# Linear attention's output projection in turns with the second FFN's norm, and four changes beside it

## The diff under test

- **Hand-over.** The last 8 output tiles of linear attention are issued in turns with the transposes of FFN 1's norm; VectorE's additions and statistics are ordered the same way.
- **Norm staging.** Normalized tiles go into four buffers instead of two; VectorE copies all of the transposed tiles, where ScalarE copied every second one. The statistics get places of their own.
- **Gate passes.** Each of the two gate passes is split in halves of 8 tiles; three of the four halves lie at three places of slot 0.
- **Last head's sums.** In the last four slots GpSimd adds the even tiles of exponentials and VectorE the odd ones, and a last addition joins them.
- **Linear attention.** The product of queries and inverse sums moves in VectorE's order behind the first eviction of values.
- **Loads.** The odd tiles of x from the ninth on are issued earlier; the gates go through DRAM in a layout in which one slot's rows are contiguous.

```diff
 def slot_groups(n):                      # slot 0
-            if t2 == 3:
-                placed.append((t2, ("og",)))
-            if 8 <= t2 < 12:
-                placed.append((t2, ("gt", t2 - 8)))
+            if t2 in (1, 4, 9):
+                placed.append((t2, ("gate", (t2 > 1) * 1, (t2 != 4) * 1)))
+            if t2 in (8, 9, 13, 14):
+                placed.append((t2, ("gt", (8, 9, 13, 14).index(t2))))
...
-        LNT = VH
+        LNT = (VH[:, 0:1024], VH[:, 1024:2048], EXPT, CTXH)
...
 # GpSimd
             def add_exponentials(f, n, t2):
                 r = SL(f, n) * NT + t2
                 acc = DEN[n % 2][:, 0:512]
+                step = 1 if n < SPLIT else 2
+                if t2 % step:
+                    return
                 gp.wait_ge(S.es, r + 1)
-                if t2 == 1:
+                if t2 == step:
...
-                    S.den.on(gp.e.tensor_tensor(acc, ES(r - 1), ES(r), ALU.add))
+                    S.den.on(gp.e.tensor_tensor(acc, ES(r - step), ES(r), ALU.add))
...
 # TensorE
             def ffn(f):
                 for i in range(NT):
+                    if f == 1 and i < 8:
+                        output_tile(i + 8)
                     norm_tile(2 * f, i)
...
+            def output_tile(i):
+                if i == 4:
+                    squares(NU - 1)
+                for dh in range(2):
+                    output_job(i, dh)
...
-                for i in range(NT):
-                    if i == 4:
-                        squares(NU - 1)
-                    for dh in range(2):
-                        output_job(i, dh)
+                for i in range(8):
+                    output_tile(i)
...
 # ScalarE
             def normalize_tile(ln, i):
                 act.wait_ge(S.ln_nmr, ln * 4 + i // 4 + 1)
-                act.wait_ge(S.ln_tp, ln * NT + i - 1)
+                act.wait_ge(S.ln_tp, ln * NT + (i - 3 if i > 3 else 0))
...
-            def place_tile(ln, i):
-                act.wait_ge(S.ln_tp, ln * NT + i + 1)
-                dst = XN.ap().rearrange("p (c t) -> p c t", c=ND)[:, :, i * 128:(i + 1) * 128]
-                S.ln_xn1.on(act.e.copy(dst, PBB[1].ap().rearrange("p (c q) -> p c q", c=ND)))
...
-            def sigmoid(f, half):
-                act.wait_ge(S.sel_ev, f * 4 + 4)
-                logits = U1[:, half * 1024:(half + 1) * 1024]
+            def sigmoid(f, k):
+                act.wait_ge(S.sel_ev, f * 4 + 2 * k + 2)
+                logits = U1[:, :].rearrange("p (s x) -> p s x", s=2)[:, :, k * 512:(k + 1) * 512]
...
 # VectorE
             def layernorm(ln):
                 for i in range(4):
+                    if ln == 2:
+                        add_tile(i + 4)
                     statistics(ln, i)
                 variance(ln, 0)
                 shift(ln, 0)
                 for g in range(4):
                     for k in range(4):
+                        if ln == 2 and g < 2:
+                            add_tile(4 * g + 8 + k)
                         if g < 3:
                             statistics(ln, 4 * g + 4 + k)
-                        if k % 2:
-                            place_tile(ln, 4 * g + k - 1)
+                        place_tile(ln, 4 * g + k)
...
+            def add_odd(f, n, t2):
+                r = SL(f, n) * NT + t2
+                dve.wait_ge(S.es, r + 1)
+                if t2 == 3:
+                    dve.wait_ge(S.dn_ps, SL(f, n) - 1)
+                    S.odd.on(v.tensor_tensor(ODD(n), ES(r - 2), ES(r), ALU.add))
+                else:
+                    dve.wait_ge(S.odd, odd_count(f, n, t2) - 1)
+                    S.odd.on(v.tensor_tensor(ODD(n), ODD(n), ES(r), ALU.add))
+
+            def join_sums(f, n):
+                dve.wait_ge(S.den, den_count(f, n, 14))
+                dve.wait_ge(S.odd, odd_count(f, n, 15))
+                S.odd.on(v.tensor_tensor(ODD(n), ODD(n), DEN[n % 2][:, 0:512], ALU.add))
...
             def ffn(f):
                 layernorm(2 * f)
-                gates(f, 0)
+                gates(f, 0, 0)
                 for g in lead_groups():
                     group(f, g)
-                for n in range(NSL):
+                for n in range(SPLIT):
                     for _, g in slot_groups(n):
                         group(f, g)
+                for n in range(SPLIT, NSL):
+                    placed = slot_groups(n)
+                    for t2 in range(NT):
+                        for at, g in placed:
+                            if at == t2:
+                                group(f, g)
+                        if t2 % 2 and t2 > 1:
+                            add_odd(f, n, t2)
+                        if n > SPLIT and 4 <= t2 < 8:
+                            gate_context(t2 - 4)
+                    join_sums(f, n)
...
                     state_copy(u, 2)
-                    if more:
-                        for z in range(2):
-                            normalize_query(u + 1, z)
                     state_copy(u, 3)
...
                     if more:
-                        for g in range(2):
-                            evict_values(u + 1, g)
+                        evict_values(u + 1, 0)
+                        for z in range(2):
+                            normalize_query(u + 1, z)
+                        evict_values(u + 1, 1)
```

More of the change, by code:

```diff
@@ L63 @@
     "gt_ps", "gt_ev", "qk_ps", "qk_ev", "qk0_ev", "v_ps", "vacc", "vh", "s_ps", "es", "ctx_ps",
-    "den", "dn_ps", "lden", "rden", "cs", "gctx", "o_ps", "o_ev",
+    "den", "odd", "dn_ps", "lden", "rden", "cs", "gctx", "o_ps", "o_ev",
     "g1_ps", "g1_ev", "kp_ps", "qp_ps", "vp_ps", "gp_ps", "pq_ev", "vev",
@@ L105 @@
 NSL = H * 4
+SPLIT = NSL - 4
 def prologue_groups(g):
@@ L176, in bank_numbers @@
                   + list(final_groups())):
-        if group[0] not in ("ctx", "og"):
+        if group[0] not in ("ctx", "gate"):
             banks[group] = len(banks) % 4
@@ L253, in build_program @@
          S.gt_ps, S.gt_ev, S.qk_ps, S.qk_ev, S.qk0_ev, S.v_ps, S.vacc, S.vh, S.s_ps, S.es, S.ctx_ps,
-         S.den, S.dn_ps, S.lden, S.rden, S.cs, S.gctx, S.o_ps, S.o_ev,
+         S.den, S.odd, S.dn_ps, S.lden, S.rden, S.cs, S.gctx, S.o_ps, S.o_ev,
          S.g1_ps, S.g1_ev, S.kp_ps, S.qp_ps, S.vp_ps, S.gp_ps, S.pq_ev, S.vev,
@@ L377, in CARRY @@
             return LNS[:, z:z + 1]
+        MV = VACC[:, 0:32]
+        NMR = VACC[:, 32:48]
+        RSTD = VACC[:, 48:64]
+        STATS = (VACC[:, 64:76], VACC[:, 76:88])
         GNWS = LNS[:, 8:16]
@@ L431, in UZ, with den_count, odd_count, ODD @@
             return u * 2 + z
+        def den_count(f, n, t2):
+            done = f * (SPLIT * 15 + (NSL - SPLIT) * 7)
+            if n < SPLIT:
+                return done + n * 15 + t2
+            return done + SPLIT * 15 + (n - SPLIT) * 7 + t2 // 2
+        def odd_count(f, n, t2):
+            return (f * (NSL - SPLIT) + n - SPLIT) * 8 + (t2 - 1) // 2
+        def ODD(n):
+            return KH[:, (n % 2) * 1024:(n % 2 + 1) * 1024].bitcast(F32)
+        def wait_summed(engine, f, n, t2):
+            if n < 0:
+                engine.wait_ge(S.den, den_count(f - 1, NSL, 0))
+            elif n < SPLIT or t2 % 2 == 0:
+                engine.wait_ge(S.den, den_count(f, n, max(1 + n // SPLIT, t2)))
+            else:
+                engine.wait_ge(S.odd, odd_count(f, n, max(3, t2)))
         def sp_program(e):
@@ L443, in sp_program @@
             for p in range(len(P.all)):
-                if p == P.last(("qk", 0, 0)):
+                if p == P.last(("fsel", 0)):
                     for i in range(9, NT, 2):
@@ L600, in denominators @@
                 pe.wait_ge(S.const_in, 5)
-                pe.wait_ge(S.den, SL(f, n) * 15 + 15)
+                if n < SPLIT:
+                    pe.wait_ge(S.den, den_count(f, n, 15))
+                else:
+                    pe.wait_ge(S.odd, odd_count(f, n + 1, 1))
                 pe.wait_bank(freed, b)
-                S.dn_ps.on(mm(PSB[b], ONESF[:, :], DEN[n % 2][:, 0:512], True, True))
+                total = DEN[n % 2][:, 0:512] if n < SPLIT else ODD(n)
+                S.dn_ps.on(mm(PSB[b], ONESF[:, :], total, True, True))
                 freed[b] = (S.lden, SL(f, n) + 1)
@@ L909, in spread_gates @@
                 act.wait_ge(S.gctx, SL(f, n) * 4)
-                rows = gsc.ap()[f * 64 + h * 8:f * 64 + (h + 1) * 8, q4 * 512:(q4 + 1) * 512]
-                S.gbc.on(act.e.dma_start(GBC.rearrange("p (x t) -> p x t", x=E), rows.partition_broadcast(128)))
+                row = (f * 4 + q4) * 64 + h * 8
+                run = gsc.ap()[row:row + 8, :].rearrange("x t -> (x t)")
+                S.gbc.on(act.e.dma_start(GBC, run.partition_broadcast(128)))
             def ffn(f):
@@ L915, in ffn @@
                     deviation(2 * f, g)
-                    if g > 1:
+                    normalize_tile(2 * f, 4 * g)
+                    normalize_tile(2 * f, 4 * g + 1)
+                    if g == 3 or (f, g) == (0, 2):
```

(76 more changed lines are left out.)

82 lines of the change are left out of this document (34 added, 48 removed).

## The program it belongs to

```python
x = x + 0.5 * ffn(layernorm(x))        # FFN 0
x = x + linear_attention(layernorm(x))
x = x + 0.5 * ffn(layernorm(x))        # FFN 1

def ffn(x):
    # gate: sigmoid of 64 logits, the best 2 of 8 experts per head, normalized
    gate_v, gate_o = get_sel_gate(x, sel_v_w), get_sel_gate(x, sel_o_w)
    q, k = x @ q_w, x @ k_w
    xv = einsum('bsd,hedp->bshep', x, v_w)
    v = einsum('bshep,bshe->bhsp', xv, gate_v)
    att = softmax(q @ k.T * SCALE)
    ctx = einsum('bhqk,bhkp->bqhp', att, v)
    weighted = ctx[:, :, :, None, :] * gate_o[..., None]
    return einsum('bshep,hepd->bsd', weighted, o_w)

def linear_attention(x):
    q, k, v = silu(x @ Wq), x @ Wk, x @ Wv
    z = cumlogsumexp(k); k = exp(k - z)
    o = scan(S = exp(g) * S + k v; o = q S)      # chunks of 128 tokens
    gate = x @ Wg1 @ Wg2
    o = o * rsqrt(mean(o * o) + EPS) * g_norm_weight * silu(gate)
    return o @ Wo
```

## The kernel as it stood

| | before |
|---|---|
| time, median of 3 runs (lowest to highest) | 3201.72 us (3187.41 to 3660.14) |
| the profiled execution's own time | 3187.7 us |
| its span | 3186.2 us |
| TensorE busy | 2906.3 us (91%) |
| VectorE busy | 1754.6 us (55%) |
| GpSimd busy | 1552.5 us (49%) |
| ScalarE busy | 942.3 us (30%) |

### Profiler output for the unedited kernel

How to read it: one execution, slowest core, us unless ns; L and a number is a source line. 1 busy time by engine, 2 the same in 40 slices (tenths; PEclk the granted TensorE clock), 3 DMA queues, 4 the chain that set the end, 5 groups by cost and what they waited for, 6 DMA issues and landing times.

```text
span 3186.2 us, 49750 instructions; the slowest of 8 cores (3164.8 to 3186.2 us)
## 1 busy us (share of the span) xinstructions
PE 2906.3 (91%) x14168; PEld 1359.8 (43%) x14168; DVE 1754.6 (55%) x3853; ACT 942.3 (30%) x1513; POOL 1552.5 (49%) x1612
## 2 busy tenths in 40 slices
PE   4799999999999999767888778999999999999987
PEld 3344444444444444324555443444444444444433
DVE  3764656565656565345666557456555555555544
ACT  4122222222222222325555131222222222222232
POOL 1355656565656555740110114565656565656464
PEclk9899999999999999888999889999999999999999
DMA  6142434343444323430121103353444343424144
GB/s 194 56 120 77 93 80 93 80 94 82 92 82 93 82 59 63 107 83 1 41 58 36 53 28 92 94 96 77 97 77 96 80 93 80 94 79 87 36 78 132
DMA packets 205160, 257.68 MB, mean 81 GB/s; under 512 B 12768, under 2 KB 132192, under 8 KB 204896
## 3 DMA queue, kind: packets, MB, share of 16 engines
q1 hardware_dynamic: 133088, 173.06, 20.2%
q10 hardware_dynamic: 71808, 81.44, 15.3%
HBM read 245.54 MB, written 8.91 MB: 80 GB/s over the span
## 4 chain that ended last, share of the span: by engine, by line
PE 71%; DVE 10%; issue 7%; DMA 6%; ACT 4%; POOL 2%; DVEq 0%; ACTq 0%; SPq 0%; POOLq 0%
PE psp L536 59%; PE psb L536 6%; PE pbb L536 5%; DMA STG<-fo 3%; DVE ARN L1128 3%; DVE VACC L1113 2%; PE pbb L543 1%; DVE U L1169 1%; ACT VH L851 1%; DVE CTXN L1122 1%; DMA STG<-fk_t 1%; POOL SC L496 1%; DMA STG<-fq_t 1%; DVE VH L1182 1%; ACT L963 1%
## 5 line engine op out<-in xcount | busy, mean ns | idle before, releaser
L1137 DVE SCALAR_TENSOR_TENSOR X<-psp,X 128x512 f32<-128x512 f32 x512 | 352.2, 688 | 633.6 <-PE psp L536 633.2
L931 ACT ACTIVATE CTXH<-psb 128x512 bf16<-128x512 f32 x512 | 304.9, 597 | 1039.6 <-PE psb L536 928.7
L931 ACT ACTIVATE EXPT<-psb 128x512 bf16<-128x512 f32 x512 | 305.4, 597 | 828.6 <-PE psb L536 723.8
L536 PE MATMUL psp<-WB,ARN 128*128 128x512 bf16 x1792 | 424.8, 384 | 22.4 <-DVE ARN L1128 14.6
L536 PE MATMUL psp<-WA,XN 128*128 128x512 bf16 (+1 forms) x2048 | 420.3, 355 | 18.6 <-DVE VACC L1113 18.6
L496 POOL TENSOR_TENSOR SCR<-SCR,CTXH 128x512 f32<-128x512 f32 x256 | 315.4, 1232 | 221.4 <-ACT CTXH L931 216.6
L1113 DVE SCALAR_TENSOR_TENSOR VACC<-psp,GTM,VACC 128x128 f32<-128x128 f32 x1536 | 419.8, 341 | 3.2 <-DVE VACC L1113 2.4
L536 PE MATMUL psp<-ARN 128*128 128x512 bf16 x1536 | 375.4, 390 | 21.3 <-DVE ARN L1128 13.5
L496 POOL TENSOR_TENSOR SC<-SC,CTXH 128x512 f32<-128x512 f32 x256 | 310.2, 1212 | 123.0 <-ACT CTXH L931 115.4
L1110 DVE TENSOR_SCALAR VACC<-psp,GTM 128x128 f32<-128x128 f32 x512 | 173.9, 347 | 355.3 <-PE psp L536 341.8
L456 POOL CAST WA<-STG 128x512 bf16<-128x512 f32 x208 | 142.6, 688 | 435.4 <-PE psp L536 270.8
(11 more groups left out here) (123 smaller groups left out, 3118.6 us busy)
## 6 DMA issues: line engine op xcount, KB each, us to landing
STG<-fv SPq DMA_DIRECT2D x256, 256.0 KB, 2.8
STG<-fo SPq DMA_DIRECT2D x256, 256.0 KB, 2.9
ARN<-gsc ACTq DMA_DIRECT2D x64, 1024.0 KB, 13.5
STG<-fq_t SPq DMA_DIRECT2D x32, 256.0 KB, 4.7
STG<-fk_t SPq DMA_DIRECT2D x32, 256.0 KB, 2.8
y<-X ACTq DMA_DIRECT2D x16, 512.0 KB, 7.9
X<-x ACTq DMA_DIRECT2D x10, 512.0 KB, 16.4
STG<-wk_t SPq DMA_DIRECT2D x16, 256.0 KB, 2.9
```

The source lines that it names most:

```text
L536: return pe.e.matmul(out, lhsT, rhs, start=start, stop=stop, skip_group_check=True)
L931: S.es.on(act.e.activation(ES(r), BS[r % 2], AF.Exp, scale=SCALE_FFN))
L1137: S.o_ev.on(v.scalar_tensor_tensor(x, PSB[BANK["o", n, j]], 0.5, x, ALU.mult, ALU.add))
```

## On the chip

Change in run time: -3.5%.

The changed kernel takes 3092.3 us (median of 4 runs, 3081.46 to 3179.1). Against the kernel before the ratio is 0.9647, with a 95% interval of 0.9555 to 0.9739: about 3.5% faster. The profiled execution took 3102.5 us (before: 3187.7), on a slowest core of 3100.8 us; core 0 of the same execution took 3081.3 us.

A forecast was written before the change was run, and what follows sets the result against it. TensorE was taken to bound the kernel, busy 2906 of 3186 us; savings of 25 + 18 + 18 + 7 + 6 + 12 = 86 us, trimmed to 78 for VectorE's added work, gave 3187.7 - 78, about 3110 us, range 3068 to 3152.

The forecast's parts named there:

- the units of linear attention: Linear attention: query multiplication placed behind the first eviction in VectorE's queue, against 33.2 us of TensorE waits for evicted values; about 12 us.
- the last heads: Last four slots: VectorE adding every second tile of exponentials returns about 18 us in the first FFN, 7 in the second.
- the hand-over with the second FFN's gates: Linear attention to second FFN: about 25 us from interleaved output tiles, about 9 us from half gate passes.
- the first FFN's start: First FFN's two gate passes, split in halves, taken to be worth as much as the second's: about 9 us.
- linear attention's norm: Transposes' 26.2 us of waits for normalized tiles: four staging buffers and a ScalarE free of placing save about 6 us.
- The half passes of the gates: Each FFN's gates: four half passes cost half or less of TensorE's 17.0 us waits for value sums, saving about 9 us.
- The hand-over: Linear attention to second FFN: eight output tiles cover most of TensorE's 27.7 us wait for normalized tiles, about 25 us.
- The way to a slower time: Scores wait twice as long on VectorE: 33 us more in linear attention, 29 in last heads; about 3225 us; slower 0.04.

## Looking back

### Why the prediction was right in sum and wrong in its terms

The forecast was 3110 us, with 3068 to 3152 us as the range; the measured median is 3092.3 us. The direction was right, and so were the stretches in which the change acts. That the sum came out close was luck, since its terms were wrong and their errors nearly cancelled: the units of linear attention gained 46.1 us where 12 were forecast, the last heads 30.5 us where 25 were forecast, but from a part of the change that had no term, the hand-over with the second FFN's gates 21.6 us where 34 were forecast, the first FFN's start 2.9 us where 9 were forecast, and linear attention's norm lost 1.3 us where 6 were to be gained.

**The main cause of the gain, by the stage times, is the new place of the query products in linear attention.** VectorE goes through its list in order. Before, it stood at these products until ScalarE had made the queries' Silu, 54.1 us in 16 units, and with it stood the evictions of values that free PSUM banks for TensorE. With the products behind the first eviction the 16 units fell from 268.2 to 222.1 us, 46.1 of the 100.6 us that the stages gained in the median of the cores. With only this order put back, the units of the changed kernel took 265.7 us; with only this order changed, those of the kernel before took 223.6 us.

*The step that failed:* the prediction put the query multiplication behind the first eviction and priced that at "about 12 us". TensorE's 33.2 us of waits for evicted values were taken as if two thirds of them would stay. The wait went to 2.2 us, and TensorE's busy time fell by another 14.9 us for the same matmuls, since the mean granted clock in the stretch rose from 0.93 to 0.99. The prediction counted waits only. The cause of the wait was in the trace as well, as VectorE's 54.1 us behind ScalarE, and it was larger than the wait that it caused.

**The second cause had no term in the prediction: the gates' rows in DRAM.** The prediction let VectorE add every second tile of exponentials in the last four slots and expected 18 us from it in the first FFN and 7 us in the second. The last heads did get 23.3 + 7.2 = 30.5 us shorter, but not by the split sums: with the sums put back on GpSimd they got another 7.9 + 1.2 us shorter (5 to 8 us in the first FFN, against the four runs that had the split and the new rows). With the gates' rows made contiguous as the only change to the kernel before, they got 32.0 + 7.3 us shorter. That the scores waited for exponentials which GpSimd had not yet summed was read rightly, but the reason was taken to be too much adding. GpSimd in fact stood 43 us before its weight casts in FFN 0's last head, because the loads ran beside the gates' read, 1 MB in runs of 1 KB, which took 13.2 us to land; the sums stood behind the casts. With the read at 4.9 us those waits were about 12 us, and GpSimd had time for all the sums. With the read slow, the split is worth 12.5 us in FFN 0 and nothing in FFN 1. The list of changes mentioned the layout; no price was put on it. In the kernel's whole time the new rows alone gained even more than the new place of the query products alone, about 70 us against about 43 (ratios 0.978 and 0.987, each to the kernel before on its own chip), and only 39.3 of the 70 us lie in the last heads' median. With the old rows the cores differ by up to 25 us there and the slowest one counts, which may be the rest; that is not shown. Undone in the changed kernel, where the split takes a part of the load, the rows cost 10.8 + 9.2 us in the last heads, less than the 43.6 us of the query products in the units.

**The half passes of the gates** were to save 9 us in each FFN, as TensorE's waits behind the whole passes were to be halved. FFN 0's start to slot 4 got only 2.9 us shorter. Spreading the halves over slot 0 is what failed: with the same halves back to back this stretch took 4.6 us less, and the second FFN's 2 to 4 us less. Value sums and gate passes share VectorE's list in order, so TensorE waits 10.5 us for value sums and 4.2 us for the gates' transposes with the halves spread, 13.7 us with them together, and 21.3 us with the whole passes before (core 0, second FFN). What may have helped in both is that the first half's sigmoid no longer waits for all logits: VectorE's wait for it fell from 11.3 to 0.5 us; no run separates it.

**The hand-over** was priced at 25 us. The stretch from the first output addition to FFN 1's slot 4 gained 34.0 - 12.4 = 21.6 us, of which the interleaving is 12.8 us: with it undone alone the stretch grew by that much. Spreading the half passes takes 2 to 4 us away, so 11 to 13 us are left for the other parts there. The trace points to the earlier sigmoid and to the norm's staging; these two were not run apart, and their shares stay open. The 27.7 us of TensorE's waits for normalized tiles were counted as nearly all recoverable, but 22.2 us were left when the norm ran by itself with four buffers, and 12.1 us are left with the interleaving.

**Linear attention's norm** was to gain 6 us from four buffers and from ScalarE placing nothing. It got 1.3 us longer, and the transposes still wait 25.9 us there (26.2 us before).

**The way to a slower time** that the prediction named was that VectorE, in order through gate halves, odd sums and query products, makes TensorE's scores wait longer. Two of the three did cost something against the changed kernel without them, though far less than was feared: the spread gate halves 4.6 us and 2 to 4 us, the odd sums 7.9 + 1.2 us. For the odd sums it was by that mechanism: the scores waited 16.2 us with them and 6.4 us without (core 0, first FFN). In linear attention it was the other way about.

### What to carry to other kernels

When an engine waits for another that works in order, look at what that other engine itself waits for at the head of its list, and move that item back; price the move by the whole wait and by the matmuls that ran at the lower clock behind it, and be ready for either clock, since only some of the waits lowered it here. When an engine holds up others, ask whether it is busy or stands before a load, since taking work from it does little in the second case. A part of a change that only alters how a read is laid out deserves a term of its own. Two parts of this change, the spread gate halves and the split sums, cost time once the rest was in place, and only taking each out alone showed it.

### What the runs showed of the hardware

The same 1 MB read, spread to 128 partitions, landed in 13.3 us (median of 64, core 0) as eight runs of 1 KB for each partition and in 5.8 us as one run of 8 KB. The page "DMA: Bandwidth & Descriptors" of the Trainium skill, in its section "Specifications", gives 512 B as the smallest transfer for line rate; both sizes are above that, yet the trace has the longer runs landing in less than half the time, so the trace does not agree, and the measurement decides. The quickest of the 64 took 7.2 us with the short runs and 4.2 us with the long ones; both kinds ran beside weight loads, and neither was run by itself. What hurt was not a wait for the read, of which VectorE's waits in FFN 0's last head show none, but the 256 KB weight loads beside it, of which single ones kept GpSimd waiting up to 9.9 us.

A wait of about 2 us could cost more than itself. Behind nine of 14 such waits in linear attention's units the granted clock fell to the lower level, and eight matmuls took 3.08 to 3.50 us; behind the other five, and everywhere without the wait, they took 1.89 us. Over the units the mean granted clock was 0.93 with the waits and 0.99 without, and the same matmuls took 227.2 and 212.3 us. With only the order of the query products put back the waits were the same, but five of 14 lowered the clock, and the mean was 0.96.
